# Selective scan of a four-layer hybrid block: three of four state groups through TensorE, all products and the state copy on GpSimd, input map read by pieces from DRAM

## The chip, the cores and the metric

The kernel runs on one Trainium2 chip, on all 8 of its cores, as one program. Four cores work on each of two images. The time is the device time of the slowest core in microseconds (us). TensorE multiplies matrices and transposes through PSUM, VectorE runs the recurrence, ScalarE the exponentials and copies, GpSimd elementwise products in SBUF (it doesn't touch PSUM here), and SyncE issues the DMAs.

## The reference, cut to what matters

Four layers follow one another. Only the first is touched, a convolution followed by a selective scan of a 64 by 64 map with 256 inner channels and 16 states, in four directions k (rows, columns, and both reversed):

```
delta = jax.nn.softplus(dts + dt_bias[None, :, :, None])
def step(h, inp):
    d_t, x_t, B_t, C_t = inp
    dA = jnp.exp(d_t[..., None] * As)
    h = dA * h + (d_t * x_t)[..., None] * B_t[:, :, None, :]
    y = jnp.einsum('bkdn,bkn->bkd', h, C_t)
    return (h, y)
...
return ys + Ds[None, :, :, None] * xs
```

The term (d_t * x_t) * B_t is called the inflow of a state, dA its decay.

## The kernel before, in words

Every core does the whole scan layer for its image. `conv_branch` makes the map `xc` (256 channels as two halves f of 128 partitions, 4096 points) in eight chunks of 512 points. `selective_scan` then goes through T = 32 pieces: four directions, eight pieces of 512 points each (index t). A piece has 16 "pairs" n: 128 partitions hold 4 states times 32 channels, the two halves f make the two scans of a pair, and 16 pairs cover 16 states times 256 channels. The groups of four states are 0 (n = 0, 2, 4, 6), 1 (n = 1, 3, 5, 7), 2 (n = 8, 10, 12, 14) and 3 (n = 9, 11, 13, 15).

A pair goes through these steps, each on its engine, joined by semaphores:

- ScalarE: the decay, two `Exp` of 128x512 (L940), into PSUM (`ps_da`) for even n and SBUF (`da_sb`) for odd n. A ring of four: the decay of pair x waits for the scans of pair x-2.
- The inflow, in one of two ways. Odd n is "turned": ScalarE scales transposed rows of u = delta * x by B (L888, sixteen 128x256 instructions for each four pairs, into `ub_tok`), and TensorE transposes them into `ps_inflow` (L720, eight to a pair), one pair ahead of the scan (`LEAD` = 1). Even n is "direct": one 128x1024 product of u and B, both replicated over partitions by DMA (L644, into the pair's `h`), on GpSimd for n in `POOL_N` = (2, 4, 6, 10, 14), four pairs ahead of its own work, and on VectorE for n = 0, 8, 12.
- VectorE: two scans `h = decay * h + inflow` (L1031), 128x512 each, starting from `state`.
- ScalarE: `save` copies the last column of both halves to `state` (L899, 128x2), right after the next pair's decay.
- GpSimd: h times C in place, 128x1024 (L1061), once the state is saved.
- TensorE: sums over the states into `ps_y` (L737), three pairs behind (`LAG` = 3). `h` is a ring of eight.

Every engine has its instructions in a fixed written order. Between the pairs of piece t stands what later pieces need: delta and u of piece t+1 (ten small operations on ScalarE and VectorE for each half, in `prepare`), the projection for piece t+3 (L660), and after pair 3 the copy of the finished `ps_y` into `y` (L904). SyncE's queue does in order, for each piece: store the B and C rows, load `b_rep` and `c_rep`, and for each of four q replicate `d_rep` and `u_rep` (held in `xt`), four DMAs each (L1091). The loads of `c_rep` for groups 0 and 1 wait for the product of pair 7 of the piece before, `d_rep` of q for the decays of the pairs before 10, 12, 14 and 16. The squares of the next piece's delta (L837, pair 1) wait until all of `u_rep` has landed, since u and `poly` are one buffer.

Ahead of the first piece TensorE turns the high half of the map (L746) and VectorE writes the skip term Ds * x of the whole map into `y` (L969, L972). The map itself stays in SBUF.

Of the kernel before, what the change touches and what calls it, by code (L numbers as in the profile page):

```python
# [43 lines left out]
POOL_N = (2, 4, 6, 10, 14)  # L44
DVE_PAIRS = HALF - len(POOL_N)
# [3 lines left out]
RING = 4  # L49
# [305 lines left out]
def conv_branch(nc, b, xt, cm, wa, gscale, gshift, xc, chosen, operators):  # L355
# [3 lines left out]
    with ExitStack() as ctx:  # L359
# [13 lines left out]
        half_done = p.sem("half_done")  # L373
        S4, K, ALLM = chosen.S4, chosen.K, chosen.ALLM
# [12 lines left out]
        with nc.Block() as block:  # L387
            @block.sync
            def _(sp):
# [10 lines left out]
                sp.wait_ge(m_stored, 32)  # L400

# [115 lines left out]
            def _(act):  # L517
# [26 lines left out]
def selective_scan(nc, b, cm, wa, xproj, xd, dtw, xc, y, staged, xt, x_cm, dtw_all):  # L544
# [6 lines left out]
    with ExitStack() as ctx:  # L551
# [11 lines left out]
        ub = [p.sb(f"ub_tok{s}", [P, TILES, BLOCKS, QN * DB]) for s in range(2)]  # L563
# [3 lines left out]
        b_rep = p.sb("b_rep", [P, 2, CH])  # L567
# [5 lines left out]
        ps_r = [p.ps(f"ps_inflow{f}", [P, CH]) for f in range(2)]  # L573
        da = [p.ps(f"ps_da{f}", [P, CH]) for f in range(2)] + [p.sb(f"da_sb{f}", [P, CH]) for f in range(2)]
        names = """a_clamped d_ready a_exp a_ready y_started xd_ready rows_ready bt_turned bt_copied dt_ready
            abs_ready relu_ready e_ready ln_ready sq_ready far_ready near_ready log_ready delta_ready u_ready u_turned
            u_tok_ready turned rows_stored da_ready dbx_ready pool_dbx_ready
            scanned state_saved hc_ready y_summed y_added x_loaded high_turned dtw_loaded joined""".split()
        (a_clamped, d_ready, a_exp, a_ready, y_started, xd_ready, rows_ready, bt_turned, bt_copied, dt_ready,
         abs_ready, relu_ready, e_ready, ln_ready, sq_ready, far_ready, near_ready, log_ready, delta_ready, u_ready, u_turned,  # L580
         u_tok_ready, turned, rows_stored, da_ready, dbx_ready, pool_dbx_ready,
         scanned, state_saved, hc_ready, y_summed, y_added, x_loaded, high_turned, dtw_loaded, joined) = (p.sem(name) for name in names)
        ub_ready = [p.sem(f"ub_ready{s}") for s in range(2)]
# [3 lines left out]
        b_loaded = [p.sem(f"b_loaded{g}") for g in range(2)]  # L587
# [26 lines left out]
        def is_turned(n):  # L614
            return n % KINDS == 1

        def turned_before(t, n):

            return t * HALF + n // KINDS

        def dve_before(t, n):
# [28 lines left out]
        with nc.Block() as block:  # L650
            @block.tensor
            def _(pe):
# [96 lines left out]
                for c in range(CB):  # L749
                    turn_high(c)  # L750
# [2123 lines left out]
```

## Time and profile before

| | before |
|---|---|
| runs | 3254.97, 3260.34, 3380.32 us; median 3260.34 |
| profiled execution | 3250.34 us, span of the slowest core 3248.6 us |
| spans of the cores | 3233.9 to 3248.6 us, mean granted TensorE clock 0.873 of full on the slowest |
| busy over the span | PE 2510.3, DVE 2498.7, ACT 2315.5, POOL 1944.2 us |
| scan | first product of h and C begins at 179.0 us, last begins at 1926.2 us |

Busy times over the whole span mix four layers. The change lies in the scan and just ahead of it, so the times by stage (below) are the ones to read. One piece is a 32nd of the time from the first product to the last.

### The profile page before, as it was taken

The page shows a single profiled execution, that of the slowest core. Times are in us where ns is not written, and L with a number is a line of the kernel's source. Part 1 is how long each engine was busy: PE and PEld are TensorE (multiplying, and loading weights), DVE is VectorE, ACT ScalarE, POOL GpSimd, SP SyncE. Part 2 cuts the span into 40 slices and gives each one's busy share as a digit, 9 for nine tenths or more (in the row PEclk, how much of TensorE's full clock was granted, in tenths as well). Part 3 has the DMA queues.
Part 4 walks back from the last instruction along what each step waited for, and adds up shares of the span by engine and source line. Part 5 has one row for each costly group of instructions (what it writes and reads, how often), then busy time and mean ns, then how long its engine had stood idle before and what let it go on. Part 6 is the DMA issues. An engine that isn't in the chain of part 4 may idle for free. (4 is left out here: it accounts for less than half of the span.)

```text
span 3248.6 us, 39650 instructions; the slowest of 8 cores (3233.9 to 3248.6 us)
## 1 busy us (share of the span) xinstructions
PE 2510.3 (77%) x12303; PEld 1243.7 (38%) x12303; DVE 2498.7 (77%) x2827; ACT 2315.5 (71%) x4294; POOL 1944.2 (60%) x873
## 2 busy tenths in 40 slices
PE   7567677776767677778677767779999999987776
PEld 3222222222222222222222223436777777753233
DVE  6779899899999999989999966745555555558883
ACT  2277878787878788878888753656666666659993
POOL 3279999999999999999999860003333333300001
PEclk9877888888888888787888779989999999989998
DMA  5153535353535344534353410033222222100000
GB/s 187 43 127 89 125 86 130 83 134 83 131 86 126 91 118 99 120 97 119 98 120 97 111 56 11 1 96 80 66 66 66 66 66 66 33 13 1 1 1 7
DMA packets 127858, 259.32 MB, mean 80 GB/s; under 512 B 22600, under 2 KB 48728, under 8 KB 126112
## 3 DMA queue, kind: packets, MB, share of 16 engines
q1 hardware_dynamic: 127648, 256.80, 32.0%
q8 instruction: 98, 1.61, 0.2%
q14 instruction: 112, 0.92, 0.1%
HBM read 111.42 MB, written 11.08 MB: 38 GB/s over the span
## 5 line engine op out<-in xcount | busy, mean ns | idle before, releaser
L1061 POOL TENSOR_TENSOR h<-h,c_rep 128x1024 f32<-128x1024 f32 x512 | 1198.8, 2366 | 102.1 <-ACT state L899 101.9
L1031 DVE TENSOR_TENSOR_SCAN h<-da_sb,state,ps_inflow 128x512 f32<-128x512 f32 x448 | 546.3, 1259 | 55.2 <-ACT da_sb L940 27.8
L737 PE MATMUL ps_y<-h,common_sb 128*32 128x512 f32 x2048 | 581.9, 753 | 8.6 <-POOL h L1061 8.6
L1031 DVE TENSOR_TENSOR_SCAN h<-ps_da,state,h 128x512 f32<-128x512 f32 x448 | 547.2, 1263 | 48.5 <-issue 34.2
L720 PE MATMUL ps_inflow<-common_sb,ub_tok 128*128 128x128 f32 x2048 | 379.0, 328 | 262.0 <-DVE h L1031 261.2
L2039 DVE TENSOR_TENSOR z_lo<-s_ps_z,z_hi 128x512 fp32r<-128x512 f32 x512 | 329.6, 686 | 315.2 <-ACT z_hi L2007 309.8
L644 POOL TENSOR_TENSOR h<-xt,b_rep 128x1024 f32<-128x1024 f32 x160 | 462.1, 2888 | 71.4 <-DMA xt<-poly 65.7
L720 PEld LDWEIGHTS ps_inflow<-common_sb,ub_tok 128*128 128x128 f32 x2048 | 267.9, 165 | 571.7 <-DVE h L1031 315.3
L888 ACT ACTIVATE ub_tok<-u_rows,b_tok 128x256 f32<-128x256 f32 x1024 | 452.1, 497 | 3.9 <-ACT u_rows L850 0.4
L2007 ACT ACTIVATE z_hi<-s_ps_z 128x512 fp32r<-128x512 f32 x512 | 278.1, 598 | 219.2 <-PE s_ps_o L1970 177.6
L2055 POOL TENSOR_TENSOR phi_lo<-phi_in,phi_hi 128x512 fp32r<-128x512 f32 x128 | 197.7, 1545 | 273.7 <-ACT phi_hi L1996 273.7
L940 ACT ACTIVATE da_sb<-d_rep,neg_a 128x512 f32<-128x512 f32 x512 | 338.6, 710 | 0.0
L899 ACT ACTIVATE state<-h 128x2 f32<-128x2 f32 x512 | 102.5, 200 | 321.6 <-DVE h L1031 320.0
L940 ACT ACTIVATE ps_da<-d_rep,neg_a 128x512 f32<-128x512 f32 x512 | 330.7, 680 | 0.0
L1968 PE MATMUL s_ps_o<-z_hi,m_hi 128*128 128x256 f32 x1024 | 314.3, 307 | 0.7 <-DVE z_lo L2039 0.7
L1970 PE MATMUL s_ps_o<-z_hi,m_lo 128*128 128x256 f32 x1024 | 289.9, 283 | 0.0
L1969 PE MATMUL s_ps_o<-z_lo,m_hi 128*128 128x256 f32 x1024 | 289.6, 283 | 0.0
L2048 POOL TENSOR_TENSOR x_lo<-x_in,x_hi 128x512 fp32r<-128x512 f32 x32 | 41.0, 1282 | 394.0 <-ACT x_hi L1987 394.0
L2608 POOL TENSOR_TENSOR gpart<-glate 128x256 f32<-128x256 f32 x8 | 5.8, 726 | 397.1 <-ACT glate L2563 396.5
L2257 ACT ACTIVATE th<-th 128x4096 f32<-128x4096 f32 (+3 forms) x80 | 236.0, 3027 | 7.7 <-DVE th L2312 7.7
L1968 PEld LDWEIGHTS s_ps_o<-z_hi,m_hi 128*128 128x128 f32 x1024 | 195.3, 191 | 91.8 <-issue 90.6
L2312 DVE TENSOR_SCALAR th<-g_rep,f_bias 128x1024 f32<-128x1024 f32 (+7 forms) x320 | 188.5, 655 | 41.2 <-PE ps_s L2291 40.6
(356 smaller groups left out, 4102.9 us busy)
## 6 DMA issues: line engine op xcount, KB each, us to landing
d_rep<-delta SPq DMA_DIRECT2D x512, 128.0 KB, 3.1
xt<-poly SPq DMA_DIRECT2D x512, 128.0 KB, 3.0
c_rep<-staged_bc SPq DMA_DIRECT2D x128, 256.0 KB
phi_in<-phi_table SPq DMA_DIRECT2D x128, 256.0 KB, 4.0
b_rep<-staged_bc SPq DMA_DIRECT2D x64, 256.0 KB
x_in<-x_rows SPq DMA_DIRECT2D x128, 64.0 KB, 3.0
xt<-in_x_cm_dram SPq DMA_DIRECT2D x8, 512.0 KB, 6.5
m_plus<-in_m_plus_dram SPq DMA_DIRECT2D x4, 1024.0 KB, 5.8
```

The source lines that it names most:

```text
L644: return eng.tensor_tensor(h[x % HR][:, :, :], u_rep[:, q], halves(b_rep[:, hf, :], 2), ALU.mult)
L720: mm = pe.transpose(ps_r[f][:, i * P:(i + 1) * P], ub[hf][:, i, f * QUADS + q, :], identity)
L737: pe.matmul(ps_y[part * DB:(part + 1) * DB, f, :], cm("sum4"), h[x % HR][:, f, :], start=False, stop=(n >= PAIRS - KINDS * QUADS + KINDS * ...
L888: ins = act.activation(ub[hf][:, i, :, part * DB:(part + 1) * DB], u_tok[:, i, :].rearrange("p (g c) -> p g c", c=DB), ACT.Copy, scale=b_t ...
L940: act.activation(da[v % RING][:, :], d_rep[:, q, f, :], ACT.Exp, scale=neg_a[:, t // CB, f, n:n + 1]).then_inc(da_ready, 1)
L1031: dve.tensor_tensor_scan(h[x % HR][:, f, order], da[v % RING][:, order], inflow, start, ALU.mult, ALU.add).then_inc(scanned, 1)
L1061: pool.tensor_tensor(h[x % HR][:, :, :], h[x % HR][:, :, :], halves(c_rep[:, g, :], 2), ALU.mult).then_inc(hc_ready, 1)
L1968: pe.matmul(out, hi, z, start=(kh == 0 and k == 0 and kind == 0), stop=False)
L1969: pe.matmul(out, hi, rest, start=False, stop=False)
L1970: mm = pe.matmul(out, lo, z, start=False, stop=(kh == 1 and k == KH - 1 and kind == 1))
L2007: act.activation(z_hi[unit % 2][:, kind, :, c % 4, :].bitcast(R32), ps_z[c % 3][kind][:, :].rearrange("p (k r) -> p k r", k=KH), ACT.Copy) ...
L2039: dve.tensor_tensor(z_lo[unit % 2][:, kind, :, c % 4, :].bitcast(R32), ps_z[c % 3][kind][:, :].rearrange("p (k r) -> p k r", k=KH), z_hi[u ...
```

## The change

- Groups 1, 2 and 3 are turned; only group 0 (`DIRECT_N` = 0, 2, 4, 6) stays direct. Twelve pairs are turned and four direct, where it was eight and eight. All direct products are GpSimd's, and VectorE has none.
- The transposes of even turned pairs go to `ps_even`, the PSUM banks that also take the decays of direct pairs; odd ones to `ps_odd`. Decays of turned pairs go round four SBUF buffers. ScalarE scales 48 blocks a piece instead of 32, four after each of pairs 0 to 7.
- `save` is gone from ScalarE. GpSimd copies the two end columns at the head of each pair, ahead of the direct product that it makes for the pair four later.
- `b_rep` has one group instead of two.
- The map isn't kept in SBUF during the scan. `keep` in `conv_branch` stores it by rows to DRAM chunk by chunk, and makes a column-ordered copy in the room of `y`, which is stored whole at the end. Each piece then loads its 512 points twice (`xc_weigh` for u, `xc_project` for the projection). The skip term is added by TensorE, as the map times a diagonal, when a piece of the first direction begins, so the work of L746, L969 and L972 falls away.

```diff
-POOL_N = (2, 4, 6, 10, 14)
-DVE_PAIRS = HALF - len(POOL_N)
+DIRECT_N = (0, 2, 4, 6)
+TURNED = PAIRS - len(DIRECT_N)
...
+                def keep(c):
+
+                    act.wait_ge(half_done, 2 * c + 2)
+                    act.dma_start(xc_maps[0][:, :, c * CH:(c + 1) * CH],
+                                  xc[:, :, c * ROWS:(c + 1) * ROWS, :].rearrange("p f h w -> p f (h w)")).then_inc(rows_kept, 16)
+                    act.activation(xc_cols[:, :, :, c * ROWS:(c + 1) * ROWS].rearrange("p f w h -> p f h w"),
+                                   xc[:, :, c * ROWS:(c + 1) * ROWS, :], ACT.Copy).then_inc(cols_ready, 1)
...
                     silu(c)
+                    if c:
+                        keep(c - 1)
+                keep(CB - 1)
+                act.wait_ge(cols_ready, CB)
+                act.dma_start(xc_maps[1][:, :, :], xc_cols[:, :, :, :].rearrange("p f w h -> p f (w h)")).then_inc(cols_stored, 16)
...
+        def decay(t, n, f):
+
+            return da_sb[turned_before(t, n) % 2 * 2 + f] if is_turned(n) else ps_even[f]
...
-                dve.tensor_scalar(y[:, 0], xc[:, 0], d_sum[:, 0:1], None, ALU.mult).then_inc(y_started, 1)
...
+                            if is_turned(n):
+                                if turned_before(t, n) >= 2:
+                                    act.wait_ge(scanned, 2 * two_turned_back(x) + f + 1)
+                            elif x >= 2:
+                                act.wait_ge(scanned, 2 * (x - 2) + f + 1)
...
-                        if x:
-                            save(x - 1)
...
-                            scale_turned(t, 1, part_of(QN * TILES, n, NEXT))
+                            scale_turned(t, 2 + n // (NEXT // 2), part_of(QN * TILES, n % (NEXT // 2), NEXT // 2))
...
                     for n in range(PAIRS):
                         x, g = t * PAIRS + n, group_of(n)
+                        last = CH - 1 if t // CB < 2 else 0
+                        pool.wait_ge(scanned, 2 * x + 2)
+                        pool.tensor_copy(state[:, :, n:n + 1], h[x % HR][:, :, last:last + 1]).then_inc(state_saved, 1)
                         later, nn = divmod(n + POOL_LEAD, PAIRS)
-                        if nn in POOL_N and t + later < T:
-                            scale_direct(pool, t + later, nn).then_inc(pool_dbx_ready, 1)
+                        if nn in DIRECT_N and t + later < T:
+                            scale_direct(t + later, nn)
...
+                    if t + 1 < T and t:
+                        load_weigh(t + 1)
                     store_rows(t)
                     sp.wait_ge(rows_stored, 16 * (t + 1))
-                    load_b(t, 0)
+                    load_b(t)
...
+                    if t + 3 < T:
+                        load_project(t + 3)
```

On GpSimd, from pair 8 of the second piece on (h0 to h7 are the ring, pair 8 is again h0), before:

```order
L644 TENSOR_TENSOR h4<-xt,b_rep 128x1024
L1061 TENSOR_TENSOR h0<-h0,c_rep 128x1024
L1061 TENSOR_TENSOR h1<-h1,c_rep 128x1024
L644 TENSOR_TENSOR h6<-xt,b_rep 128x1024
L1061 TENSOR_TENSOR h2<-h2,c_rep 128x1024
L1061 TENSOR_TENSOR h3<-h3,c_rep 128x1024
```

The same engine in the changed kernel, from pair 0 of the second piece:

```order
L1066 COPY state<-h0 128x2
L1056 TENSOR_TENSOR h4<-xt,b_rep 128x1024
L1072 TENSOR_TENSOR h0<-h0,c_rep 128x1024
L1066 COPY state<-h1 128x2
L1072 TENSOR_TENSOR h1<-h1,c_rep 128x1024
L1066 COPY state<-h2 128x2
L1056 TENSOR_TENSOR h6<-xt,b_rep 128x1024
L1072 TENSOR_TENSOR h2<-h2,c_rep 128x1024
L1066 COPY state<-h3 128x2
L1072 TENSOR_TENSOR h3<-h3,c_rep 128x1024
```

A copy of the pair's end state now stands ahead of everything that GpSimd does for a pair, and the direct products of a piece stand in pairs 12, 14, 0 and 2 only.

On ScalarE, pairs 0 and 1 of the second piece, before:

```order
L940 ACTIVATE ps_da0<-d_rep,neg_a 128x512
L940 ACTIVATE ps_da1<-d_rep,neg_a 128x512
L899 ACTIVATE state<-h7 128x2
L888 ACTIVATE ub_tok1<-u_rows,b_tok1 128x8x32 x2
L800 ACTIVATE b_tok0<-ps_u 128x64
L940 ACTIVATE da_sb0<-d_rep,neg_a 128x512
L940 ACTIVATE da_sb1<-d_rep,neg_a 128x512
L899 ACTIVATE state<-h0 128x2
L888 ACTIVATE ub_tok1<-u_rows,b_tok1 128x8x32 x2
L829 ACTIVATE delta<-ps_p 128x512
L837 ACTIVATE poly<-ps_p,sq_bias 128x512
```

and in the changed kernel:

```order
L951 ACTIVATE ps_even0<-d_rep,neg_a 128x512
L951 ACTIVATE ps_even1<-d_rep,neg_a 128x512
L902 ACTIVATE ub_tok2<-u_rows,b_tok1 128x8x32 x4
L814 ACTIVATE b_tok0<-ps_u 128x64
L951 ACTIVATE da_sb0<-d_rep,neg_a 128x512
L951 ACTIVATE da_sb1<-d_rep,neg_a 128x512
L902 ACTIVATE ub_tok2<-u_rows,b_tok1 128x8x32 x4
L843 ACTIVATE delta<-ps_p 128x512
L851 ACTIVATE poly<-ps_p,sq_bias 128x512
```

The copy that waited for the scan of the pair before is gone, and four scalings stand where two stood.

On TensorE, pairs 11 to 13 of a piece, before (L737 sums a pair's states, L693 and L660 prepare later pieces):

```order
L693 MATMUL ps_u<-common_sb,poly 128x128 x4
L737 MATMUL ps_y<-h0,common_sb 32x512 x2
L720 MATMUL ps_inflow0<-common_sb,ub_tok1 128x128 x4
L720 MATMUL ps_inflow1<-common_sb,ub_tok1 128x128 x4
L737 MATMUL ps_y<-h1,common_sb 32x512 x2
L660 MATMUL ps_u<-xc_b0,xproj_sb 40x512 x2
```

and in the changed kernel:

```order
L713 MATMUL ps_u<-common_sb,poly 128x128 x4
L741 MATMUL ps_even0<-common_sb,ub_tok2 128x128 x4
L741 MATMUL ps_even1<-common_sb,ub_tok2 128x128 x4
L762 MATMUL ps_y<-h0,common_sb 32x512 x2
L741 MATMUL ps_odd0<-common_sb,ub_tok3 128x128 x4
L741 MATMUL ps_odd1<-common_sb,ub_tok3 128x128 x4
L762 MATMUL ps_y<-h1,common_sb 32x512 x2
L680 MATMUL ps_u<-xc_project,xproj_sb 40x512 x2
L741 MATMUL ps_even0<-common_sb,ub_tok2 128x128 x4
```

Each pair now has its eight transposes, and the preparing matmuls of the next pieces stand between them.

## Rows read from the trace of the kernel before

**Rows 1.** Busy time over the scan in four stretches: us, PE, PEld, DVE, ACT, POOL

```profile
sum 1748.00, PE 1255.93 PEld 447.75 DVE 1611.19 ACT 1392.75 POOL 1640.53; mean PE 313.98 PEld 111.94 DVE 402.80 ACT 348.19 POOL 410.13
```

**Rows 2.** Groups by line, 170 to 1950 us: xcount, busy, mean ns, idle before

```profile
L1061 POOL TENSOR_TENSOR h<-h,c_rep 128x1024 f32<-128x1024 f32 x512 | 1198.8, 2366 | 102.1 <-ACT state L899 101.9
...
L644 POOL TENSOR_TENSOR h<-xt,b_rep 128x1024 f32<-128x1024 f32 x160 | 462.1, 2888 | 71.4 <-DMA xt<-poly 65.7 <-PE ps_y L737 3.3 <-issue 2.1
...
L720 PE MATMUL ps_inflow<-common_sb,ub_tok 128*128 128x128 f32 x2048 | 379.0, 328 | 262.0 <-DVE h L1031 261.2
...
L644 DVE TENSOR_TENSOR h<-xt,b_rep 128x1024 f32<-128x1024 f32 x95 | 195.3, 2055 | 0.0
...
L899 ACT ACTIVATE state<-h 128x2 f32<-128x2 f32 x512 | 102.5, 200 | 321.6 <-DVE h L1031 320.0
```

**Rows 3.** Instructions of GpSimd in order of time: start us, us

```profile
947.36 2.37 POOL L644 TENSOR_TENSOR h<-xt,b_rep 128x1024 f32<-128x1024 f32 x1
949.67 4.71 POOL L1061 TENSOR_TENSOR h<-h,c_rep 128x1024 f32<-128x1024 f32 x2
954.31 2.39 POOL L644 TENSOR_TENSOR h<-xt,b_rep 128x1024 f32<-128x1024 f32 x1
```

**Rows 4.** Instructions of VectorE in order of time

```profile
165.76 1.22 DVE L644 TENSOR_TENSOR h<-xt,b_rep 128x1024 f32<-128x1024 f32 x1 [7.56 <-DMA xt<-poly]
...
965.21 6.46 DVE L644 TENSOR_TENSOR h<-xt,b_rep 128x1024 f32<-128x1024 f32 x1
...
980.08 2.42 DVE L1031 TENSOR_TENSOR_SCAN h<-da_sb,state,ps_inflow 128x512 f32<-128x512 f32 x2
982.42 2.43 DVE L1031 TENSOR_TENSOR_SCAN h<-ps_da,state,h 128x512 f32<-128x512 f32 x2
```

**Rows 5.** Small groups of GpSimd over the whole span, by form

```profile
L2608 POOL TENSOR_TENSOR gpart<-glate 128x256 f32<-128x256 f32 x8 | 5.8, 726 | 397.1 <-ACT glate L2563 396.5
...
L2611 POOL TENSOR_TENSOR go<-go,gpart 128x128 f32<-128x128 f32 x8 | 3.6, 454 | 0.6
...
L2866 POOL MEMSET const-float32-1.0<- 128x1 f32 x1 | 0.1, 99 | 0.0
```

**Rows 6.** GpSimd ahead of the scan, L416 reading what L413 wrote

```profile
42.65 3.60 POOL L413 TENSOR_TENSOR m_minus<-m_minus,chosen_small 128x2048 f32<-128x2048 f32 x1 [3.16 <-DMA m_minus<-in_m_minus_dram]
46.33 4.59 POOL L416 TENSOR_TENSOR m_minus_acc<-m_minus_acc,m_minus 128x2048 f32<-128x2048 f32 x1
```

**Rows 7.** Instructions of ScalarE in order of time

```profile
938.22 1.32 ACT L940 ACTIVATE da_sb<-d_rep,neg_a 128x512 f32<-128x512 f32 x2
939.45 0.20 ACT L899 ACTIVATE state<-h 128x2 f32<-128x2 f32 x1
939.54 1.29 ACT L888 ACTIVATE ub_tok<-u_rows,b_tok 128x256 f32<-128x256 f32 x3
940.74 1.29 ACT L940 ACTIVATE ps_da<-d_rep,neg_a 128x512 f32<-128x512 f32 x2
```

**Rows 8.** SyncE's queue in order of time, and a DMA issue row with its time to landing

```profile
976.80 1.05 SPq L1074 DMA_DIRECT2D c_rep<-staged_bc  x2
980.91 2.47 SPq L1091 DMA_DIRECT2D d_rep<-delta  x4
983.49 3.77 SPq L1091 DMA_DIRECT2D xt<-poly  x4
...
xt<-poly SPq DMA_DIRECT2D x512, 128.0 KB, 3.0
```

**Rows 9.** Waits in the scan: engine, line, waited for, us in total, times, longest

```profile
ACT poly L837 <- DMA xt<-poly: 20.7, 20, 2.2
```

**Rows 10.** End of the convolution and start of the scan, and the issue row of 512 KB loads

```profile
124.30 0.69 ACT L533 ACTIVATE xc_b<-psc_b,wa_sb 128x512 f32<-128x512 f32 x1 [3.27 <-DVE psc_b L463]
...
137.86 1.88 PE L660 MATMUL ps_u<-xc_b,xproj_sb 128*40 128x512 f32 x4
...
xt<-in_x_cm_dram SPq DMA_DIRECT2D x8, 512.0 KB, 6.5
```

More of the change, by code:

```diff
@@ L400, in _ @@
                 sp.wait_ge(m_stored, 32)
+                sp.wait_ge(rows_kept, 16 * CB)
             @block.gpsimd
@@ L562, in selective_scan @@
         u_tok = p.sb("u_rows", [P, TILES, 2 * P])
-        ub = [p.sb(f"ub_tok{s}", [P, TILES, BLOCKS, QN * DB]) for s in range(2)]
+        ub = [None] + [p.sb(f"ub_tok{g}", [P, TILES, BLOCKS, QN * DB]) for g in range(1, NG)]
+        xw = [p.sb(f"xc_weigh{s}", [P, 2, CH]) for s in range(2)]
+        xp = p.sb("xc_project", [P, 2, CH])
+        skip = p.sb("skip_diag", [P, 2, P])
         d_rep = p.sb("d_rep", [P, QUADS, 2, CH])
@@ L586, in selective_scan @@
         c_loaded = [p.sem(f"c_loaded{g}") for g in range(NG)]
-        b_loaded = [p.sem(f"b_loaded{g}") for g in range(2)]
+        b_loaded = p.sem("b_loaded")
         T = KD * CB
@@ L658, in project @@
                         pe.wait_ge(u_tok_ready, 2 * max(1, t - 1))
+                    if t < 2:
+                        pe.wait_ge(weigh_loaded[t], 16)
+                    else:
+                        pe.wait_ge(project_loaded, 16 * (t - 1))
+                    some = xw[t] if t < 2 else xp
                     for half in range(2):
-                        mm = pe.matmul(ps_u[0:XD, :], xproj[:, t // CB, half, :], piece(xc, t, half),
+                        mm = pe.matmul(ps_u[0:XD, :], xproj[:, t // CB, half, :], some[:, half, :],
                                        start=(half == 0), stop=(half == 1))
@@ L728, in add_y @@
                             pe.wait_ge(y_added, t)
-                        else:
-                            pe.wait_ge(y_started, 1 + CB)
                         for half in range(2):
-                            pe.matmul(ps_y[:, half, :], identity, piece(y, t, half), start=True, stop=False)
+                            if t < CB:
+                                pe.wait_ge(skip_ready, 3)
+                                pe.wait_ge(weigh_loaded[t % 2], 16 * (t // 2 + 1))
+                                mm = pe.matmul(ps_y[:, half, :], skip[:, half, :], xw[t % 2][:, half, :], start=True, stop=False)
+                            else:
+                                mm = pe.matmul(ps_y[:, half, :], identity, piece(y, t, half), start=True, stop=False)
+                        mm.then_inc(y_begun, 1)
                     pe.wait_ge(hc_ready, x + 1)
@@ L875, in prepare, with scale_turned @@
                         copy_rows(t + 3)
-                def scale_turned(t, hf, some):
+                def scale_turned(t, g, some):
                     if len(some) and some[0] == 0:
                         if t:
-                            act.wait_ge(turned, 2 * turned_before(t - 1, (hf + 1) * HALF))
+                            act.wait_ge(turned, 2 * turned_before(t - 1, HALF if g == 1 else PAIRS))
                         act.wait_ge(bt_copied, t + 1)
@@ L1030, in scan @@
                             start = state[:, f, n:n + 1]
-                        dve.tensor_tensor_scan(h[x % HR][:, f, order], da[v % RING][:, order], inflow, start,
+                        dve.tensor_tensor_scan(h[x % HR][:, f, order], decay(t, n, f)[:, order], inflow, start,
                                                ALU.mult, ALU.add).then_inc(scanned, 1)
```

189 lines of the change are left out of this document (96 added, 93 removed).

## The prediction

> **What bounds the kernel now.** I read the busy times by stage first, since the whole-span figures mix four layers. In the scan GpSimd is busy 1640.5 of 1748 us, VectorE 1611.2, ScalarE 1392.8, TensorE 1255.9 [rows 1]. Divided by 32 pieces that is 51.3, 50.3, 43.5 and 39.2 us, while a piece takes 54.7 us (16/511 of the 1747.2 us from the first product's start to the last's). So two engines are nearly full, and neither alone gives the 54.7.
>
> The groups by line say what they are full of. GpSimd makes 16 products with C and 5 direct ones per piece; the direct ones last 2888 ns in the mean, the others 2366 [rows 2]. In order of time a direct product with nothing against it is followed after 2.31 us, and two products with C after 4.64, so 2.32 each [rows 3]. VectorE's direct product takes 1.22 us while GpSimd idles, 2055 ns in the mean and 6.46 us where it falls into GpSimd's chain of products [rows 2, 4]. That blocked product is the joint: behind it wait the scans, ScalarE's state copies (320 us in total) and then GpSimd's products (101.9 us) [rows 2]. VectorE and GpSimd hold each other up once or more a piece, and that is how 51.3 and 50.3 become 54.7.
>
> **VectorE.** It loses three direct products a piece, 195.3 us in all with the blocking in them [rows 2]: (1611.2 - 195.3)/32 = 44.2 us a piece are left. No instruction of it in the scan reads two SBUF tensors of that size any more, so the collision should vanish, both ways. Two scans follow in 2.34 us [rows 4], which fits: 16 of them are 37.4, the rest is the preparing of delta and u.
>
> **GpSimd.** It loses one direct product in five, and gains 16 copies of 128x2. Products: 16 + 4, at 2.315 by spacing = 46.3 us. The copy isn't in the trace. Its lower bound is a MEMSET of one column, 99 ns; the upper a product of 128x128, 454 ns [rows 5]. From 128x256 (726) and 128x128 (454) a product costs 2.13 ns a column, which leaves 0.18 us for one with hardly any columns, and I take that, as the copy is nearest to it. Queued instructions overlap by 0.05 us (2366 against 2.315), so 16 x 0.13 = 2.1 us. The product of the pair waits for the copy. GpSimd waiting for its own result leaves a gap of 0.08 us (42.65 + 3.60 to 46.33) [rows 6] in place of the overlap, 0.13 us in the 12 pairs where no direct product stands between: 1.6 us. Sum 46.3 + 2.1 + 1.6 = 50.0 us. With the bounds: 46.8 with cheap, unnoticed copies, and 46.3 + 16 x 0.54 = 54.9 if a copy costs 0.454 and the gap. GpSimd becomes the fullest engine, and the copy's price decides the change.
>
> I count by spacing, not by duration. The Trainium skill (Perfetto Trace Analysis, GPSIMD Engine Instruction) says that a GpSimd span in a profile isn't reliable and is to be timed from start to start. By durations the 20 products would be 47.3 us, which adds 1.0 us a piece or 32 us in all; rows 3 side with the spacing.
>
> **ScalarE.** A decay pair takes 1.23 us, a state copy 0.09 when it doesn't wait, three scalings 1.20, so 0.40 each [rows 7]. 43.5 + 16 x 0.40 - 16 x 0.10 = 48.3 us. What else goes is the in-order wait for the scan of the pair before (320 us); the decays may now run up to two pairs ahead, which hides the rest of that. ScalarE comes close to GpSimd.
>
> **TensorE.** 64 transposes a piece cost 379.0/32 = 11.8 us, so 32 more cost 5.9: 45.2 us, at the clock granted now. The first-direction skip product replaces a matmul of equal size. Before, each turned pair had a direct one behind it; in pairs 8 to 15 now every scan needs eight transposes made while the scan before it runs, between waits for GpSimd's products three pairs behind.
>
> **SyncE and the DMAs.** Two loads of 512 KB come and one of 256 KB goes, of some 5.5 MB a piece; their issues stand in slack. What matters is a lag. `c_rep` for groups 0 and 1 waits for product 7, and the replication stands behind it: 1.05 + eight groups of four at 2.47 + a landing of 3.0 = 23.8 us [rows 8]. Only then may ScalarE square for the next piece in pair 1, which it already waited for 20 times [rows 9]. From there to the decay of pair 7 it has six decay pairs (7.4), twenty scalings (8.0) and about 5 of copies and small steps, 20 us; with scan 2.4 and copy and product 2.5 the ring closes in 49 us. At 54.7 it was loose; at 50 it isn't, because GpSimd now runs three or four pairs behind VectorE and so releases SyncE late.
>
> **Ahead of the scan.** The last activation of the convolution ends at 125.0, the first projection begins at 137.9 after the skip work [rows 10]. Now come two column copies and DMA issues on ScalarE (no row for them; 128x1024, so about twice 0.65, up to 2 us each), the landing of the last row store (3.0 to 6.5), and a load of 512 KB (6.5), which shares the engines with a 4 MB store of the columns. That puts the projection between 137 and 150; I take 144, so 6 us later, bounds 0 and 12. The column copies of the other chunks lie in ScalarE's idle time of 3.3 us ahead of each activation, where VectorE bounds.
>
> **The sum.** Four resources at 50.0, 48.3, 45.2 and 44.2 us and a ring of 49, coupled by leads of two to four pairs. Pairs 12 to 3 are heavy for GpSimd, 0 to 7 for ScalarE, 8 to 15 for TensorE; the leads even most of that out, not all. I add 1.5 us for it (today the same coupling costs 3.4 above the fullest engine, but with the collision in it): 51.5 us a piece. 32 x (54.7 - 51.5) = 102 us less, 6 more: the profiled execution's 3250.3 becomes 3154, and the median, 10 us above it, about 3163.
>
> **A rule against it.** Rows 3 and 4 have 2.3 us on GpSimd for what VectorE does in 1.22 alone. The Trainium skill (GPSIMD Engine Reference, Engine selection) says the same, that elementwise work belongs on VectorE, twice as fast. By that rule VectorE should keep its three products at 1.22, and would be full for 44.2 + 3.7 = 47.9 us. The 6.46 us row is why it isn't so here: The Trainium skill (SBUF, Who interferes with whom) has a VectorE instruction with two SBUF inputs blocked for as long as a GpSimd instruction that reads SBUF holds the shared port. The row is longer than two GpSimd products, so the trace agrees with blocking; the price paid is 2.06 in the mean.
>
> **Rivals.**
> - *All overlaps.* The copies near 0.1 us, ScalarE's 48.3 plus 1 is the bound: 49.3 to 50 us a piece, 3250 + 10 - 150 to 173 + 6, so 3093 to 3116. For it: VectorE has 5 us of slack. Against: the ring of 49. Chance 0.13.
> - *The coupling eats it.* Replications issued at 3.77 instead of 2.47, as in one of the rows [rows 8], or TensorE late in pairs 8 to 15. Three such issues lengthen the ring by 4 to 53 us, and GpSimd's lag stays: 52.5 to 54.5, time 3196 to 3260. For it: every resource within 6 us of the next, where two were before. Chance 0.28.
> - *Slower: the copy is dear.* If copy and self-wait cost more than (54.7 - 46.3)/16 = 0.52 us a pair, less 0.01 for the entry, GpSimd alone needs more than today. At the upper bound of 0.54 it is 54.9 us; with the coupling of 1.5 on it 56.4, so 3260 + 54 + 6 = 3320. For it: GpSimd had no instruction this small with an input in the trace. Chance 0.09.
> - *Nothing goes back.* That the collision stays because another VectorE instruction meets GpSimd: the scans read one SBUF tensor and one PSUM bank in both kernels, and never lengthened a product with C. I give it no chance of its own.
>
> **How the numbers follow.** The forecast (50.5 to 52.4 us a piece, 3130 to 3195) has 0.50. The range takes in the coupling rival up to 3260 and the quick rival down to 3095: 3095 to 3260. A measurement of this kernel tells about 2% from no change, 65 us, so faster means below 3195: 0.50 + 0.13 = 0.63 less a little of the forecast's edge, 0.61. Within 2%: 0.30. Slower: 0.09.
>
> **What the profile would show.** Right: 16 GpSimd copies a piece near 0.2 us, direct products all near 2.32 by spacing, GpSimd busy over 95% of the scan and starting products three or four pairs behind the scans; no VectorE row of 6 us; VectorE waiting 5 us or more a piece, on ScalarE's decays or TensorE's transposes; `y_b` copies waiting for TensorE's sums, the squares waiting for `xt` more often than 20 times; first scan near 182. Wrong would be copies of 0.4 us or a wait of GpSimd for scans in every piece, which would mean that another engine bounds.

## The result, and the profile after

The changed kernel takes 3343.0 us (median of 4 runs, 3326.8 to 3432.1), the kernel before 3284.0 beside it (4 runs). In some executions of both kernels the cores of one die showed a lower granted clock and took some per cent longer: the medians here and below hold these executions, the ratios leave them out. The ratio is 1.0236, 95% interval 1.017 to 1.0302: slower by 2.4%, with all of the interval on the slower side, where 3% faster was forecast. 3343.0 us is also outside the range of 3095 to 3260.

The profiled execution takes 3326.8 us, against 3250.3 of before. This is the line of GpSimd's products with C in the whole trace (min, median and longest in ns, first and last start):

```profile
L1072 POOL TENSOR_TENSOR h<-h,c_rep x512: 2331/2362/2390, 191.2 to 2006.0; 128x1024 f32<-128x1024 f32 x171
```

And the busy times over the scan in four stretches from 200 to 2000 us, which answer to [rows 1]:

```profile
sum 1800.00, PE 1351.79 PEld 561.93 DVE 1418.31 ACT 1540.80 POOL 1546.25; mean PE 337.95 PEld 140.48 DVE 354.58 ACT 385.20 POOL 386.56
```

The first product starts at 191.2 and the last at 2006.0 instead of 179.0 and 1926.2. The entry is 12.2 us later, and from first to last product there are 1814.8 us instead of 1747.2, 67.6 more. That is 79.8, and the rest of the kernel gives 3 back. So the loss is in the scan: 16/511 of 1814.8 is 56.8 us a piece, where it was 54.7. A piece has, by the last row, GpSimd busy for 48.8 us, ScalarE 48.6, VectorE 44.8 and TensorE 42.7. No engine is full; before, two nearly were. A coupling binds.

Groups by line from 170 to 2000 us, which answer to [rows 2] (xcount, busy, mean ns, idle before and who ended it):

```profile
L1072 POOL TENSOR_TENSOR h<-h,c_rep 128x1024 f32<-128x1024 f32 x509 | 1202.5, 2362 | 56.1 <-POOL state L1066 0.9
...
L1056 POOL TENSOR_TENSOR h<-xt,b_rep 128x1024 f32<-128x1024 f32 x128 | 301.3, 2354 | 234.9 <-issue 107.0 <-DMA xt<-poly 72.8 <-PE ps_y L762 55.2
...
L1066 POOL COPY state<-h 128x2 f32<-128x2 f32 x509 | 96.4, 189 | 40.8 <-DVE h L1034 40.6
...
L902 ACT ACTIVATE ub_tok<-u_rows,b_tok 128x256 f32<-128x256 f32 x1536 | 657.0, 496 | 3.6
```

The copy has a price now, 0.189 us. A direct product lasts 2354 ns in place of 2888, and VectorE has no product left to collide with. What is new is the idle time ahead of the direct products, 234.9 us where 71.4 stood. 72.8 of it belongs to the first piece. The rest, 107.0 + 55.2, is in the scan: 5.1 us a piece.

Where in the piece that is, GpSimd's instructions show in order of time (start, duration):

```profile
1001.22 0.18 POOL L1066 COPY state<-h 128x2 f32<-128x2 f32 x1
1001.54 2.36 POOL L1072 TENSOR_TENSOR h<-h,c_rep 128x1024 f32<-128x1024 f32 x1
1003.85 0.18 POOL L1066 COPY state<-h 128x2 f32<-128x2 f32 x1
...
1012.11 2.36 POOL L1072 TENSOR_TENSOR h<-h,c_rep 128x1024 f32<-128x1024 f32 x1
...
1025.99 0.19 POOL L1066 COPY state<-h 128x2 f32<-128x2 f32 x1
1031.57 2.34 POOL L1056 TENSOR_TENSOR h<-xt,b_rep 128x1024 f32<-128x1024 f32 x1 [5.38 <-PE ps_y L762]
...
1038.79 0.19 POOL L1066 COPY state<-h 128x2 f32<-128x2 f32 x1
1038.93 2.35 POOL L1056 TENSOR_TENSOR h<-xt,b_rep 128x1024 f32<-128x1024 f32 x1
1041.24 2.34 POOL L1072 TENSOR_TENSOR h<-h,c_rep 128x1024 f32<-128x1024 f32 x1
```

From copy to copy a pair takes 2.63 us, where a product by itself takes 2.31. So the copy, and the wait of the product for it (the self-wait), cost 0.32; ahead of a direct product the copy costs 0.14 (1038.79 to 1038.93). By this spacing GpSimd has 20 x 2.31 + 12 x 0.32 + 4 x 0.14 = 50.6 us of work a piece. The product of 1012.11 is pair 7's; the copy of 1025.99 is pair 12's, and behind it the direct product of the next piece's pair 0 waits for 5.4 us. The row blames TensorE's sums (L762). The other thing that this product waits for is the replicated u, and that has its own history, in SyncE's queue of the same stretch and in the share of the DMA engines (40 slices of 0.7 us from 1012 on):

```profile
1014.49 1.09 SPq L1085 DMA_DIRECT2D c_rep<-staged_bc  x2
1015.69 2.58 SPq L1124 DMA_DIRECT2D d_rep<-delta  x4
1018.36 2.37 SPq L1124 DMA_DIRECT2D xt<-poly  x4
```

```profile
DMA  0000012999999999999999982596926579889999
```

SyncE starts right behind pair 7's product (1012.11 + 2.36 = 1014.47), since the `c_rep` loads wait for it. The loads of `c_rep` and `d_rep` stand ahead of u in the queue. The issue of u ends at 1020.73, and the DMA engines are full from 1017 to 1028. The direct product starts 17.1 us after pair 7's ended, and in between GpSimd had four pairs and a copy, 11.7 us with a wait of 1.0 for a scan in them. The difference is the idle time.

The sum that the row blames is that of pair 8, the last to read the place h0 that the direct product writes. On TensorE it is the first L762 behind the preparing matmul of pair 11 and the transposes for pair 12:

```profile
1021.11 0.66 PE L713 MATMUL ps_u<-common_sb,poly 128*128 128x128 f32 x4
1021.60 1.04 PE L741 MATMUL ps_even<-common_sb,ub_tok 128*128 128x128 f32 x8
1022.57 1.05 PE L762 MATMUL ps_y<-h,common_sb 128*32 128x512 f32 x4
```

It ended at 1023.6, before GpSimd even came to pair 12 and 8 us before the direct product started. The load of `b_rep`, which this product also reads, was issued at 1002.65, and the DMA engines stand idle in the first slices from 1012 on, so it had landed. So u is left, and the first experiment tests it.

Waits in the scan (engine, line, waited for: us in total, times, longest), the first of them answering to [rows 9]:

```profile
ACT poly L851 <- DMA xt<-poly: 51.9, 29, 2.6
...
DVE h L1034 <- issue: 204.2, 120, 6.2
...
ACT delta L843 <- DMA d_rep<-delta: 64.6, 27, 5.4
```

ScalarE now stands for 51.9 + 64.6 us, 3.6 a piece, ahead of the square and the logarithm of the next delta, until the replications have landed. The scans' largest wait, 6.4 us a piece, is put down to nothing that the trace names.

And the entry, which answers to [rows 10]: column copies on ScalarE, the load, the projection, the first scan.

```profile
123.18 1.98 ACT L543 ACTIVATE y_b<-xc_b 128x1024 f32<-128x1024 f32 x1
...
144.73 3.63 PE L680 MATMUL ps_u<-xc_weigh,xproj_sb 128*40 128x512 f32 x4 [27.77 <-DMA xc_weigh<-staged_xc]
...
168.80 2.46 SPq L1124 DMA_DIRECT2D d_rep<-delta  x4
...
186.37 2.34 DVE L1034 TENSOR_TENSOR_SCAN h<-ps_even,h 128x512 f32<-128x512 f32 x2 [18.23 <-ACT ps_even L951]
```

Issue rows of the page, size and time to landing:

```profile
xt<-poly SPq DMA_DIRECT2D x512, 128.0 KB, 3.6
xc_weigh<-staged_xc SPq DMA_DIRECT2D x32, 512.0 KB, 11.5
```

### The profile page after: what moved, and what is told of

Same layout as the page of the kernel before. It is cut to its first block and busy times, and to the rows that moved or that the text cites. A ratio compares the mean times of both kernels' runs of the same rounds, so it can differ in the third digit from the quotient of the medians.

```text
span 3325.0 us, 42169 instructions; the slowest of 8 cores (3309.5 to 3325.0 us)
## 1 busy us (share of the span) xinstructions
PE 2608.3 (78%) x13295; PEld 1357.3 (41%) x13295; DVE 2301.5 (69%) x2725; ACT 2488.7 (75%) x4302; POOL 1869.4 (56%) x1353
## 5 line engine op out<-in xcount | busy, mean ns | idle before, releaser
L1072 POOL TENSOR_TENSOR h<-h,c_rep 128x1024 f32<-128x1024 f32 x512 | 1209.5, 2362 | 56.6 <-POOL state L1066 0.9
L762 PE MATMUL ps_y<-h,common_sb 128*32 128x512 f32 x2048 | 627.5, 710 | 271.0 <-POOL h L1072 270.5
L1034 DVE TENSOR_TENSOR_SCAN h<-da_sb,state,ps_odd 128x512 f32<-128x512 f32 x448 | 546.7, 1261 | 166.2 <-issue 97.6
L902 ACT ACTIVATE ub_tok<-u_rows,b_tok 128x256 f32<-128x256 f32 x1536 | 657.0, 496 | 3.6
L951 ACT ACTIVATE da_sb<-d_rep,neg_a 128x512 f32<-128x512 f32 x768 | 509.4, 711 | 36.8 <-DVE h L1034 36.7
L1056 POOL TENSOR_TENSOR h<-xt,b_rep 128x1024 f32<-128x1024 f32 x128 | 301.3, 2354 | 234.9 <-issue 107.0
L741 PEld LDWEIGHTS ps_odd<-common_sb,ub_tok 128*128 128x128 f32 x2048 | 268.4, 163 | 284.6 <-issue 131.6
L741 PE MATMUL ps_odd<-common_sb,ub_tok 128*128 128x128 f32 x2048 | 340.5, 319 | 27.5 <-ACT ub_tok L902 20.5
L1034 DVE TENSOR_TENSOR_SCAN h<-ps_even,state,h 128x512 f32<-128x512 f32 x224 | 274.3, 1266 | 119.0 <-issue 78.6
L1034 DVE TENSOR_TENSOR_SCAN h<-da_sb,state,ps_even 128x512 f32<-128x512 f32 x224 | 273.2, 1261 | 30.3 <-ACT da_sb L951 19.3
L762 PEld LDWEIGHTS ps_y<-h,common_sb 128*32 128x32 f32 x2048 | 78.9, 116 | 469.3 <-POOL h L1072 391.2
## 6 DMA issues: line engine op xcount, KB each, us to landing
xc_weigh<-staged_xc SPq DMA_DIRECT2D x32, 512.0 KB, 11.5
```

Source lines behind the costliest of these rows:

```text
L741: mm = pe.transpose(inflow_bank(n, f)[:, i * P:(i + 1) * P], ub[g][:, i, f * QUADS + q, :], identity)
L762: pe.matmul(ps_y[part * DB:(part + 1) * DB, f, :], cm("sum4"), h[x % HR][:, f, :], start=False, stop=(n >= PAIRS - KINDS * QUADS + KINDS * ...
L902: ins = act.activation(ub[g][:, i, :, part * DB:(part + 1) * DB], u_tok[:, i, :].rearrange("p (g c) -> p g c", c=DB), ACT.Copy, scale=b_to ...
L951: act.activation(decay(t, n, f)[:, :], d_rep[:, q, f, :], ACT.Exp, scale=neg_a[:, t // CB, f, n:n + 1]).then_inc(da_ready, 1)
L1034: dve.tensor_tensor_scan(h[x % HR][:, f, order], decay(t, n, f)[:, order], inflow, start, ALU.mult, ALU.add).then_inc(scanned, 1)
L1056: pool.tensor_tensor(h[x % HR][:, :, :], u_rep[:, q], halves(b_rep[:, :], 2), ALU.mult).then_inc(dbx_ready, 1)
```

## The experiments

The theory: **the direct product of pair 0 comes too early for its data.** Pair 0 was VectorE's; now GpSimd makes it in pair 12 of the piece before, five pairs after the product that lets SyncE start. A wait of GpSimd in mid piece holds up the later products, with them the sums on TensorE, the free places of the ring `h` and the next piece's product 7, which again starts SyncE: a loop. The rivals: the copies on GpSimd are what costs; the two map loads of a piece delay the replication; ScalarE's square in pair 1 closes the ring (the prediction's own). In the table "piece" is 16/511 of the time between the starts of the first and the last product with C in the profiled execution, "L1056 idle" GpSimd's idle time ahead of direct products, all causes but the 64 to 85 us that end with the first piece's DMA.

| kernel | median us (runs) | ratio to before, 95% | first product us | piece us | L1056 idle us |
|---|---|---|---|---|---|
| before | 3260.3 (3) | 1 | 179.0 | 54.7 | 6 |
| after | 3343.0 (4) | 1.0236 [1.017, 1.0302] | 191.2 | 56.8 | 162 |
| u first | 3239.4 (6) | 0.9915 [0.9879, 0.9951] | 203.2 | 53.6 | 20 |
| copies on ScalarE | 3336.5 (4) | none | 194.4 | 55.2 | 38 |
| lead 2 | 3255.6 (10) | 0.9956 [0.9921, 0.9991] | 191.6 | 54.3 | 9 |
| no map loads | 3393.2 (4) | 1.0232 [1.0156, 1.0308] | 193.9 | 57.2 | 168 |
| square later only | 3393.1 (6) | none | 195.0 | 56.9 | 155 |
| u first, square later | 3208.7 (4) | 0.9847 [0.9829, 0.9866] | 192.3 | 53.0 | 28 |
| the same, copies on ScalarE | 3279.0 (10) | 1.0077 [1.0043, 1.011] | 192.1 | 55.3 | 14 |
| before, copies on GpSimd | 3381.1 (6) | 1.0259 [1.0192, 1.0326] | 180.0 | 57.1 | 48 |
| u first, square later, lead 3 | 3195.4 (4) | 0.978 [0.9727, 0.9833] | 191.7 | 52.7 | 4 |
| u first, square later, lead 2 | 3182.7 (5) | 0.9741 [0.9697, 0.9785] | 191.5 | 52.4 | 0.4 |

Where no ratio stands, go by the spans of the profiled executions, 3280.0 us for the copies on ScalarE and 3335.6 for the square later only, beside 3325.0 for after. Piece and idle time come from one execution of each kernel.

**u first.** SyncE replicates u of q = 0 ahead of everything that waits for products, with the same issues in another order. The edit frees u of the wait for product 7, and moves `c_rep` back.

```diff
-                    for g in range(KINDS):
-                        load_c(t, g)
                     for q in range(QUADS):
+                        if q == 0:
+                            sp.wait_ge(u_ready, 2 * t + 2)
+                            if t:
+                                sp.wait_ge(dbx_ready, direct_before(t - 1, KINDS * q + 1))
+                            replicate(u_rep, u, q, u_loaded)
...
+                        if q == 0:
+                            for g in range(KINDS):
+                                load_c(t, g)
```

> The changed kernel, with SyncE's queue in another order only: the replication of u for pairs 0 and 1 goes first in a piece, then that of delta, and the loads of c_rep for groups 0 and 1 come after both. Theory W (GpSimd stands still 5.1 us a piece in pair 12, until u for the direct product of pair 0 has landed, since its DMAs are issued behind the loads that wait for product 7): u lands before pair 12, GpSimd's idle time ahead of direct products falls from 162 us to under 40, and the time by 80 to 160 us, to 3170 to 3250. Theory C (the 16 copies on GpSimd and its waits for itself are what costs): within 15 us of the changed kernel's 3327. Theory D (the new loads of the map crowd the queue): little, within 30 us.

```profile
L1072 POOL TENSOR_TENSOR h<-h,c_rep 128x1024 f32<-128x1024 f32 x512 | 1209.9, 2363 | 56.6 <-POOL state L1066 0.9
L1056 POOL TENSOR_TENSOR h<-xt,b_rep 128x1024 f32<-128x1024 f32 x128 | 301.7, 2357 | 104.6 <-DMA xt<-poly 84.7 <-issue 12.9 <-PE ps_y L762 5.4
...
L1066 POOL COPY state<-h 128x2 f32<-128x2 f32 x512 | 96.9, 189 | 75.1 <-DVE h L1034 75.0
```

These are GpSimd's groups from 170 to 2000 us. The idle time of the direct products in the scan falls from 162 to 20 us, and the piece from 56.8 to 53.6, although the first piece starts 12 us later, as its `c_rep` now stands behind u. Nothing that TensorE does was changed, so most of what the trace had put down to "issue" and to the sums was u not having landed. Of the 4.4 us of idle time that go, the piece gets 3.2. The order of one queue turned 2.4% slower into 0.9% faster.

**Copies back on ScalarE**, right after the next pair's decay, as before.

```diff
+                def save(x):
...
+                        if x:
+                            save(x - 1)
...
-                        pool.wait_ge(scanned, 2 * x + 2)
-                        pool.tensor_copy(state[:, :, n:n + 1], h[x % HR][:, :, last:last + 1]).then_inc(state_saved, 1)
```

> The changed kernel with the copy of the end state back on ScalarE, where it stood before, and none on GpSimd. Theory C: GpSimd gets 4.5 us a piece back (0.33 us in 12 pairs, 0.14 in 4), so 145 us less, some 3180. Theory W: GpSimd then reaches pair 12 earlier and waits there longer for the same landing; within 30 us of 3327, and perhaps slower, as ScalarE waits again for the scan of the pair before. Theory D: as W.

```profile
POOL h L1079 <- ACT state L913: 235.7, 174, 2.6
DVE h L1044 <- ACT da_sb L958: 195.6, 185, 2.2
ACT state L913 <- DVE h L1044: 153.8, 116, 3.5
```

The profiled execution gains 45 us (3281.8 against 3326.8). Neither expectation was met: not the 145 us of theory C, and more than the 30 of theory W. So the copies alone aren't the cause, and yet they aren't free in that kernel. The waits show what replaces them: GpSimd waits 235.7 us for ScalarE's copies, which wait 153.8 us for scans. Its idle time ahead of direct products falls to 38 us. With less work GpSimd reaches pair 7's product sooner, and SyncE with it; that this is how the 45 us come is a reading, not shown.

**Lead 2.** GpSimd makes direct products two pairs ahead instead of four, so pair 0's stands in pair 14.

```diff
-POOL_LEAD = 4
+POOL_LEAD = 2
```

> The changed kernel with GpSimd's direct products two pairs ahead instead of four (POOL_LEAD = 2). Theory W: pair 0's product stands in pair 14, 5.3 us later in GpSimd's order, which is about as long as the wait of 5.4 us, so the wait goes; but VectorE can now be only two pairs ahead of GpSimd at direct pairs. 3230 to 3300. Theory C: no change or slower, 3327 or more. Theory D: as W.

```profile
DVE h L1034 <- issue: 121.1, 65, 5.3
DVE h L1034 <- POOL h L1056: 109.5, 70, 3.5
...
ACT poly L851 <- DMA xt<-poly: 36.7, 24, 2.9
```

The wait ahead of direct products is gone too (9 us), by moving the consumer instead of the data. The piece goes to 54.3 us, 2.5 below after. A part comes back as scans waiting for direct products, 109.5 us.

**No map loads.** The loads of `xc_weigh` and `xc_project` after the first three are left out, so u and the projection are made from the wrong part of the map. The waits for these loads go with them.

```diff
-                    if t + 1 < T and t:
-                        load_weigh(t + 1)
...
-                    if t + 3 < T:
-                        load_project(t + 3)
```

> The changed kernel without the loads of the map for later pieces: each piece reads what the first three loads brought, so u and the projection are made from the wrong part of the map; all other work is as it was. 1 MB a piece goes from the DMA queue. Theory D: the landings get short again (3.0 us instead of 3.6 and the backlog gone), and GpSimd's wait in pair 12 halves or better, 80 us or more less. Theory W: the wait is set by the order behind product 7, and the loads stand after it, near pair 3; 0 to 30 us less. Theory C: no change.

```profile
L1056 POOL TENSOR_TENSOR h<-xt,b_rep 128x1024 f32<-128x1024 f32 x128 | 301.4, 2355 | 238.2 <-issue 137.1 <-DMA xt<-poly 70.0 <-PE ps_y L762 31.1
```

The ratio is that of after, and the idle time too (238.2 against 234.9). 59 loads of 512 KB, each some 11 us in landing, cost the scan nothing that shows. That rival falls.

**Square later only.** ScalarE's logarithm and square of the next delta's first half stand in pair 2 instead of pair 1; all else is after's.

```diff
-                    if n == 1 and t + 1 < T:
+                    if n == 2 and t + 1 < T:
                         log_dt(t + 1, 0)
```

> The changed kernel with only the logarithm and square of the first half in pair 2. Theory W: GpSimd's wait in pair 12 hangs on product 7 and SyncE's order, not on ScalarE in pair 1; a little less than 3327, 0 to 50 us. If instead ScalarE's wait in pair 1 was the cause of the loss all along: 80 us or more less.

```profile
L1056 POOL TENSOR_TENSOR h<-xt,b_rep 128x1024 f32<-128x1024 f32 x128 | 301.3, 2354 | 228.5 <-issue 104.0 <-DMA xt<-poly 73.8 <-PE ps_y L762 50.7
```

The idle time of the direct products stays (228.5), and the span is 3335.6 us against 3325.0: nothing gained, where up to 50 us less was expected. The ring that the prediction had named, over the square, isn't the one that binds in after.

**u first and square later**, with the first piece left in after's order so that its entry isn't late:

```diff
-                    for g in range(KINDS):
-                        load_c(t, g)
+                    if t == 0:
+                        for g in range(KINDS):
+                            load_c(t, g)
                     for q in range(QUADS):
+                        if q == 0 and t:
+                            sp.wait_ge(u_ready, 2 * t + 2)
...
-                    if n == 1 and t + 1 < T:
+                    if n == 2 and t + 1 < T:
```

> The kernel with u first in SyncE's queue (the first experiment), with two more edits: the first piece keeps the old order of loads, and ScalarE's logarithm and square of the next piece's first half stand in pair 2 instead of pair 1, behind that pair's decays. Theory W+R (with GpSimd's wait gone, what is left above its 50.4 us of work is ScalarE: in pair 1 it stands for the landings of the replication, 2.6 us a piece, and the decays of pair 2 and so GpSimd's pair 8 come late): the entry gives back 12 us, and the wait goes, 1.5 to 2.6 us a piece, so 3150 to 3185. Theory G (GpSimd's own chain of copy and product is the rest): only the entry, 3215 to 3235.

It takes 3208.7 us, 1.5% faster than before, between the 3150 to 3185 and the 3215 to 3235 of the two theories. Of the 31 us against "u first", 11 come from the entry (192.3 instead of 203.2) and 20 from 0.6 us a piece, which only now appear: with the first wait gone the square's place counts. The 0.6 rests on one profile of each; by the ratios (0.9915 and 0.9847) the gain is some 22 us with the entry in it.

**The same with the copies on ScalarE** asks the copy's price again, without the wait for u.

> The kernel of the run above with the late square, with the state copies on ScalarE again. Theory W+R: ScalarE is now as full as GpSimd, and gets the copies and the in-order wait back, while GpSimd waits for ScalarE after each copy; 20 to 70 us slower than that run. Theory C or G (GpSimd's copies are what costs): up to 145 us faster, at least 30.

```profile
L1079 POOL TENSOR_TENSOR h<-h,c_rep 128x1024 f32<-128x1024 f32 x512 | 1201.9, 2364 | 270.4 <-ACT state L913 269.9
L1066 POOL TENSOR_TENSOR h<-xt,b_rep 128x1024 f32<-128x1024 f32 x128 | 302.5, 2363 | 88.9 <-DMA xt<-poly 75.2 <-issue 8.0 <-PE ps_y L762 3.2
```

3279.0 against 3208.7: here the copies on GpSimd are worth 70 us, the far end of what theory W+R expected. In after they seemed to cost 45. GpSimd waits 269.9 us for ScalarE's copies, more than the 4.4 x 32 = 141 us of its own time that they take. So this part of the change is sound in the kernel without the wait for u. That its sign turns on whether GpSimd is the engine that is kept waiting is a reading.

**Before, with the copies on GpSimd** is that part of the change alone, with VectorE's direct products kept.

```diff
-                        if x:
-                            save(x - 1)
...
+                        pool.wait_ge(scanned, 2 * x + 2)
+                        pool.tensor_copy(state[:, :, n:n + 1], h[x % HR][:, :, last:last + 1]).then_inc(state_saved, 1)
```

> The kernel before, with one part of the change alone: GpSimd copies the end states. It then has 16 products, 5 direct ones and 16 copies with their self-waits: 51.3 + 4.5 = 55.8 us a piece by the durations that the changed kernel showed (0.33 us in the pairs without a direct product, 0.14 in the others). If GpSimd's load decides, the time rises by 35 us or more, 3290 to 3340. If the in-order wait of ScalarE for the scan was worth more than the copies cost, it falls or stays, 3200 to 3265.

```profile
L1061 POOL TENSOR_TENSOR h<-h,c_rep 128x1024 f32<-128x1024 f32 x510 | 1220.5, 2393 | 51.2 <-POOL state L1055 0.4
L644 POOL TENSOR_TENSOR h<-xt,b_rep 128x1024 f32<-128x1024 f32 x160 | 376.9, 2355 | 112.1 <-DMA xt<-poly 64.4 <-issue 46.2 <-POOL state L1055 1.5
L1055 POOL COPY state<-h 128x2 f32<-128x2 f32 x510 | 170.4, 334 | 8.6 <-DVE h L1028 8.4
...
L644 DVE TENSOR_TENSOR h<-xt,b_rep 128x1024 f32<-128x1024 f32 x95 | 192.4, 2025 | 94.0 <-PE ps_y L737 59.8 <-issue 34.2
```

2.6% slower, 57.1 us a piece, as expected for the case that GpSimd's load decides. The same copy lasts 334 ns in the mean instead of 189, and the instructions in order of time show what is in that mean:

```profile
955.55 0.18 POOL L1055 COPY state<-h 128x2 f32<-128x2 f32 x1
955.88 2.35 POOL L1061 TENSOR_TENSOR h<-h,c_rep 128x1024 f32<-128x1024 f32 x1
958.17 1.19 POOL L1055 COPY state<-h 128x2 f32<-128x2 f32 x1
```

```profile
956.17 3.14 DVE L644 TENSOR_TENSOR h<-xt,b_rep 128x1024 f32<-128x1024 f32 x1
```

VectorE's product starts at 956.17 and ends at 959.31, as if it had to wait for GpSimd's product to end at 958.23; the copy behind that lasts 1.19 us, until 959.36. So the copy pays what GpSimd's direct products paid before: these are down to 2355 ns from 2888, though VectorE's are all still there (2025 ns in the mean). GpSimd's 21 products alone are 48.5 us, the copies 5.3 by duration and the gaps some more: it is nearly full. By this sum the copies need the room of the fifth direct product and of VectorE's colliding ones, so the parts of the change belong together; no run takes away one of the two alone.

**Lead 3 and lead 2 on the best kernel.** The edit is `POOL_LEAD` alone. The direct products of pair 2 still waited there for u of q = 1 (`1035.32 2.35 POOL L1056` with 2.16 us idle before it).

> The kernel with u first and the square in pair 2, with POOL_LEAD = 3 in place of 4, so the direct product of pair 0 stands in pair 13 of the piece before. Theory G (what is left of the direct products' wait costs the piece time): GpSimd idles some 24 us of the scan ahead of direct products in the kernel with lead 4 (issue 12.9, PE 11.8); that goes, at most 0.75 us a piece, so 52.3 us a piece and about 3185 us. Theory S (ScalarE with its 48.3 us of work and its waits for VectorE's small steps and scans closes the piece at 53): same piece time within 0.2 us, 3205 to 3212 us; a direct product made a pair later takes nothing from anyone. GpSimd's idle time then shows up ahead of the copies, waiting for scans.

> The same with POOL_LEAD = 2: the direct product of pair 0 in pair 14. Theory G: idle ahead of direct products near zero, but the scans of pairs 0, 2, 4 and 6 wait for the direct products, since GpSimd works two to three pairs behind the scans: in the kernel with the loads in their old order and lead 2 that wait was 109.5 us in the scan (70 times). So 53.5 to 55 us a piece, 3220 to 3270 us, slower than lead 4. Theory S: no difference again, 3205 to 3215 us.

```profile
L1056 POOL TENSOR_TENSOR h<-xt,b_rep 128x1024 f32<-128x1024 f32 x128 | 301.7, 2357 | 68.2 <-DMA xt<-poly 67.8 <-POOL state L1066 0.4
L1066 POOL COPY state<-h 128x2 f32<-128x2 f32 x512 | 96.8, 189 | 62.8 <-DVE h L1034 62.6
```

```profile
DVE h L1034 <- POOL h L1056: 157.8, 91, 2.8
```

Those are the lead-2 kernel's groups of GpSimd, and VectorE's largest wait in it. Lead 3 gives 52.7 us a piece, halfway between the two expectations: some of the direct products' wait still counted. Lead 2 gives 52.4 and 3182.7 us, where both had it slower or equal. VectorE does wait for the direct products, 157.8 us, as theory G had expected, but it has the time: it is busy for 1417.75 of the 1700 us from 200 on, GpSimd for 1557.74. Of 52.4 us GpSimd now works 50.6 by spacing, and the 1.8 left are about the copies' wait for scans (62.6 us in all, 2.0 a piece). TensorE's waits for GpSimd's products fall from 159 to 44 us between lead 4 and lead 2. That a later direct product lets the products with C, and so the sums and the ring of `h`, come sooner is my reading of that; no run separates it. This is the fastest version, 2.6% below before and 4.8% below after by the ratios (0.9741/1.0236).

## Why the prediction was wrong

**The step that failed** is in the part on SyncE and in the sum, which put GpSimd's wait for u of pair 0 at nothing: "their issues stand in slack. What matters is a lag", with the square in pair 1 as the first one to wait for the replication, and GpSimd as "the fullest engine" that nothing holds up. The lag was seen, but followed to the wrong customer. The diff's line `DIRECT_N = (0, 2, 4, 6)` gives GpSimd pair 0's direct product, which was VectorE's; GpSimd makes it in pair 12, and it needs u of q = 0, the third thing behind pair 7's product in SyncE's queue. The work between them was countable ahead: four pairs and a copy, 4 x (2.315 + 0.26) + 0.2, about 10.5 us by the prediction's own prices, against 1.05 + two groups at 2.47 + a landing of 3.0, 9.0 us. Even this sum would have let it pass, with 1.5 us to spare. The landing was the second miss: u came some 11 us after its issue, not 3.0, while the two `c_rep` loads and four `d_rep` transfers ahead of it keep the DMA engines full. In the piece shown it was 17.1 us against 11.7, and over the scan GpSimd idles for 5.1 us a piece. 51.5 and 5.1 make 56.6, near the measured 56.8, but that agreement is partly luck: when "u first" took 4.4 us of the idle time away, the piece fell by 3.2. No run gives pair 0's product back to VectorE.

Point by point:

- *GpSimd's work.* 50.0 forecast, 50.6 by spacing. The copy was put at 0.18 and lasts 0.189; copy and self-wait came to 0.32 a pair instead of 0.26.
- *The collision.* Gone as forecast: direct products of GpSimd 2354 ns, products with C never above 2390. VectorE 44.8 a piece against 44.2. Nothing came back.
- *ScalarE and TensorE.* 48.6 against 48.3. TensorE's was too high, 42.7 against 45.2: the transposes last 303 and 319 ns in the mean instead of 328, and the projection's matmuls 600 instead of 839. The granted clock, a mean between its two levels, was 0.84 to 0.86 of full in the four stretches of after and 0.80 to 0.85 in those of before; that this is all of it is not shown.
- *The ring over the square.* 23.8 us from the `c_rep` issue to the last landing; measured 27.5 (1014.49 to the square at 1042.04). The squares waited 29 times, as forecast. It was not what bound: the square moved alone gained nothing, and once u was early its move was worth 0.6 us.
- *The coupling, 1.5 us.* In after there are 56.8 - 50.6 = 6.2 us above GpSimd's work, 5.1 of them idle time ahead of direct products. In the lead-2 kernel there are 1.8. So the term was about right once the wait was gone, and 51.5 is nearer to that kernel's 52.4 than to the 56.8 of the kernel that it was made for.
- *The entry.* The projection at 144.7, forecast 144. The first scan came at 186.4, not 182, and the first product 12 us later than before, not 6: the first `d_rep` issue is at 168.8, 24.1 us behind the projection's start, where it was 21.0 before (137.9 to 158.9). The projection itself took 3.63 us instead of 1.88. And from first scan to first product there are 4.8 us instead of 2.8, as a direct product now stands between them on GpSimd.
- *The rivals.* "The coupling eats it" had the right mechanism, a late replication, but was stopped at 54.5 us because the wait was placed on ScalarE. The slower rival, a dear copy, needed 0.52 us a pair for copy and self-wait and is refuted by 0.32. The price of placing the slower side on the copy was that no case held what happened.
- *The rule on engine selection.* The Trainium skill (GPSIMD Engine Reference, Engine selection) would keep elementwise work on VectorE. Against it stood the collision, which is in the traces: VectorE's row of 6.46 us in before, and copies of 1.19 us beside its products. But no run leaves VectorE its three products in the changed kernel, so the rule isn't settled here. Only pair 0's went to GpSimd, those of pairs 8 and 12 to TensorE; and what the move of pair 0's product also changed is when its data is asked for.
- *The signs to look for.* GpSimd over 95% busy was wrong: 86%. The prediction had said that a wait of GpSimd for scans in every piece would mean that another engine bounds. It waited in nearly every piece (30 times), but for a queue.

## What to carry to other kernels

When work moves from one engine to another, list for each moved instruction what it waits for and where in the new engine's order it stands, and follow every transfer that it needs back to the instruction that releases it: if that release is the engine's own, the two make a loop, and the work between them must cover issue, queue and landing. Take a landing from rows in which the same transfers stand ahead of it, not from the median. In such a loop two small edits helped here: the order of the queue, with the transfer that has the earliest customer first (0.9915 of before), and a later place for the customer (0.9956); with the square moved too they gave 0.9741. And price an engine's relief only when it is not idle for something else: the same copies seemed to cost 45 us in one kernel and saved 70 in the next.

## What the runs showed of the hardware

- A GpSimd copy of 128x2 lasts 0.189 us. Behind it a product that waits for it starts 0.14 us later, so the pair costs 0.32; one that doesn't starts 0.14 after the copy's start, which overlaps it.
- Beside VectorE products of two SBUF inputs the same copy lasts 0.334 us in the mean, a mix of copies of 0.19 and of up to 1.20 us, the long one above while VectorE's product ran.
- A replication of 128 KB pieces whose median landing is 3.6 us took about 11 (1020.73 to 1031.57) where it was issued behind loads of `c_rep` and `d_rep`. The 512 KB map loads landed after 11.5 us in the median, against 6.5 of loads of that size elsewhere [rows 10].
- A wait for a transfer can stand in the trace as "issue" or as a wait for the engine of the same instruction's other condition: of GpSimd's 162 us put down so, 142 went when u was issued earlier.
